# Two expert layers of a small vision tower walked token half by token half, unrolled, with gates per half and packed small loads

## The edit

Both expert layers take all experts of half 0 first and then all of half 1, with no hardware loops. The stages that only one half needs (normalise, transposes, split, logits, gates, beta term, statistics for the next layer) stand between units of the other half. The gates are made per half (`two_best` and `gates`; `biased_best` and `sigmoid_gates`), with an exponential as a power of e on GpSimd in place of ScalarE's Sigmoid and Exp. The eight weight splits of the first layer and the nine of the second are kept (the second's in four new buffers and in buffers of earlier layers). The sum `h` + bias for the GRU's residual, before two GpSimd operations, is made by a second addition per token tile on VectorE. Nine small loads become two (`rows`, `smalls`), and the weight loads are reordered. The attention does the scores of half 0 before the queries of half 1.

```diff
-        w1H = sb("w1H", [P, 3, P], F32R)
+        w1H = sb("w1H", [P, E0, P], F32R)
...
-        w13H = sb("w13H", [P, 3, 4, P], F32R)
+        w13_first = sb("w13_first", [P, 4, 2, 4 * P], F32R)
+        w13 += [w[:, :].rearrange("p (a c) n -> p a c n", a=2) for w in (w1H, w1L, GH, GL)]
...
+        def y0(u):
+            return bank[u % 3]
...
@@ GpSimd: order around the first layer
+            add_unit(0)
+            split_w1(6)
+            add_unit(1)
+            split_w1(7)
+            for u in range(2, 5):
+                add_unit(u)
+            gate_power(1, 1, 1)
+            for u in range(5, E0):
+                add_unit(u)
+            add_betas(0, E0)
+            add_unit(8)
+            add_unit(9)
+            root(4, 0)
+            add_unit(10)
+            derived_low(0, GH[:, 0:4], GL[:, 0:4])
+            add_unit(11)
+            add_unit(12)
             derived_low(1, GH[:, 4:8], GL[:, 4:8])
+            add_unit(13)
+            add_betas(1, 14)
+            g.wait_ge(h_done, 2)
+            add_unit(14)
             root(5, 1)
...
@@ TensorE
+            for u in range(U0):
+                w2_product(u)
+                if u == 2:
+                    transposes(3, 1)
+                if u + 2 < U0:
+                    if u + 2 == E0:
+                        x_ready(3)
+                    w1_product(u + 2)
+                if u == 5:
+                    logits(3, 1, m0_gate)
+                if u == 6:
+                    pe.wait_ge(gate_ev, 2)
+                    gates_across(0)
+                if u == 8:
+                    betas(0)
+                if u == 10:
+                    pe.wait_ge(bt_rdy, 1)
+                    gates_across(1)
+                if u == 12:
+                    betas(1)
+                if u == 13:
+                    transposes(4, 0)
...
-            betas(1)
-            transposes(4, 0)
-            pe.wait_ge(u_rdy, 2 * E0 + 4)
             x_ready(4)
             pe.wait_ge(der_lo, DERIVED)
-            q_project(0, [0, 1])
-            pe.wait_ge(last_added, 2 * HALVES)
-            q_project(0, [2, 3])
-            transposes(5, 1)
-            q_project(0, range(NH // 2, NH))
-            scores(0, 0)
-            r_project(0)
-            scores(0, 1)
+            pe.wait_ge(u_rdy, U0 - 2)
+            q_project(0, range(NH))
+            r_project(0)
+            scores(0, 0)
+            scores(0, 1)
+            transposes(5, 1)
             x_ready(5)
+            q_project(1, [0])
             r_project(1)
-            q_project(1, range(NH))
+            q_project(1, range(1, NH))
...
             x_ready(6)
-            w13_products(0, 0, 0)
-            transposes(7, 1)
+            w13_products(0)
+            logits(6, 0, m1_gate)
             pe.wait_ge(av_ev, 2 * HALVES)
-            w2_products(0, 0, 0)
-            logits(1, 0, m1_gate)
-            logits(1, 1, m1_gate)
-            x_ready(7)
-            w13_products(1, 0, 1)
+            w13_products(1)
+            for u in range(U1):
+                w2_products(u)
+                if u == 1:
+                    pe.wait_ge(gate_ev, 3)
+                    transposes(7, 1)
+                if u == 3:
+                    logits(7, 1, m1_gate)
+                if u + 2 < U1:
+                    if u + 2 == E1:
+                        x_ready(7)
+                        pe.wait_ge(gate_ev, 4)
+                    w13_products(u + 2)
...
@@ VectorE: the token stage, and the first layer
-                v.tensor_tensor(h[:, i], bank[4 + i % 2][:, 0:D], tok_b[:], ALU.add).then_inc(tok_ev, 1)
-                v.wait_ge(tok_ev, i + 1)
+                step(v.tensor_tensor(h[:, i], bank[4 + i % 2][:, 0:D], tok_b, ALU.add))
+                v.tensor_tensor(hb[:, i], bank[4 + i % 2][:, 0:D], tok_bo[:], ALU.add).then_inc(tok_ev, 1)
...
-            gru_chunk(0, 0, lambda: low_part(1, 1))
-            gru_chunk(0, 1)
-            gru_chunk(1, 0)
-            gru_chunk(1, 1)
-            residual(0, [bank[4], bank[4]], gru_out, 1, gru_hb, gru_ev)
-            residual(1, [bank[0], bank[1]], gru_out, 1, gru_hb, gru_ev, lambda: normalise(2, 0))
-            low_part(2, 0)
-            normalise(3, 1)
+            gru_chunk(0, 0)
+            gru_chunk(0, 1, lambda: low_part(1, 1))
+            residual(0, [bank[4], bank[4]], gru_out, 1, None, gru_ev)
+            gru_chunk(1, 0)
+            normalise(2, 0)
+            gru_chunk(1, 1, lambda: low_part(2, 0))
...
+            two_best(0)
+            gates(0)
+            residual(1, [bank[7], bank[7]], gru_out, 1, None, gru_ev)
+            for u in range(U0):
+                weigh(u)
+                if u == 0:
+                    normalise(3, 1)
+                if u == 2:
+                    low_part(3, 1)
+                if u == 4:
+                    two_best(1)
+                if u == 5:
+                    gates(1)
+                if u == 6:
+                    gates_out(0)
+                if u == 8:
+                    betas_out(0)
+                if u == 9:
+                    v.wait_ge(h_done, 1)
+                    half_stats(0)
+                if u == 10:
+                    normalise(4, 0)
+                    gates_out(1)
+                if u == 12:
+                    betas_out(1)
+                if u == 13:
+                    low_part(4, 0)
+
+            v.wait_ge(added, U0 - 1)
+            v.wait_ge(u_rdy, U0)
+            v.tensor_tensor(half(h, 1), half(h, 1), uu[:, (U0 - 1) % 2], ALU.add).then_inc(h_done, 1)
+            v.wait_ge(h_done, 3)
+            half_stats(1)
...
@@ VectorE: the second layer
             step(v.memset(comb1[:, 0], 1.0))
-            gated(0, 0, [0])
+            gated(0, [0])
             normalise(7, 1)
-            gated(0, 0, [1])
-            low_part(7, 1)
+            gated(0, [1])
+            biased_best(0)
+            gated(1)
+            sigmoid_gates(0)
+            for u in range(U1):
+                accumulate(u)
+                if u + 2 < U1:
+                    gated(u + 2)
+                if u == 1:
+                    low_part(7, 1)
+                if u == 4:
+                    biased_best(1)
+                if u == 6:
+                    sigmoid_gates(1)
```

More of the change, by code:

```diff
@@ L28 @@
+import math
 import concourse.bass as bass
@@ L295, in v3, with y1 @@
             return ap.rearrange("p (a b) -> p a b", b=n)
-        M0_LOADS, M1_LOADS = 6, 4
         DERIVED = 2
[L299 to L314, removed]
+        Q_BANKS, Z_BANKS = (4, 5, 1), (4, 5, 6, 7)
+        U0, U1 = HALVES * E0, HALVES * E1
+        def y0(u):
+            return bank[u % 3]
+        def y1(u, i):
+            if u == U1 - 1 and i >= 2:
+                return bank[0]
+            return bank[6 + (u % 2 if u >= E1 else 0)]
         @blk.sync
@@ L418, in _ @@
[L418 to L422, removed]
+            split_w1(0)
+            split_w1(1)
+            root(1, 1)
             root(2, 0)
             g.wait_ge(xn_rdy, 3)
-            derived_low(1, GH[:, 4:8], GL[:, 4:8])
[L426 to L447, removed]
@@ new lines, in _, with add_unit, add_betas @@
+            split_w1(3)
+            split_w1(4)
+            gate_power(0, 0, 1)
+            split_w1(5)
+            root(3, 1)
+            def add_unit(u):
+                hf = u // E0
+                g.wait_ge(u_rdy, u + 1)
+                if u % E0:
+                    g.wait_ge(added, u)
+                g.tensor_tensor(half(h, hf), half(h, hf), uu[:, u % 2], ALU.add).then_inc(added, 1)
+            def add_betas(hf, after):
+                g.wait_ge(bt_rdy, hf + 1)
+                g.wait_ge(added, after)
+                g.tensor_tensor(half(h, hf), half(h, hf), half(hb, hf), ALU.add).then_inc(h_done, 1)
@@ L607, in _ @@
-            with act.Fori(0, E0 // 2 - 2) as j:
-                m0_body(j, False)
-            m0_body(E0 // 2 - 2, False)
-            m0_body(E0 // 2 - 1, True)
+            relu(0)
+            relu(1)
+            act.wait_ge(small_mm, 1)
+            act.activation(att_small[:], bank[3][:, 0:3 * NH], ACT.Copy)
+            act.activation(att_ob[:], bank[3][:, D:2 * D], ACT.Copy).then_inc(small_ev, 1)
+            square(0)
+            w2_centre(2)
+            relu(2)
+            square(1)
@@ new lines, in _, with logits @@
+            for n in range(NH):
+                pe.matmul(bank[3][:, NH + n:NH + n + 1], wqT[:, n], att_b[:, 1, n:n + 1], start=True, stop=True)
+            pe.matmul(bank[3][:, 2 * NH:3 * NH], ones[:], bqk[:], start=True, stop=True)
+            for n in range(NH):
+                ins = pe.matmul(bank[3][0:1, 2 * D:3 * D], att_b[:, 2, n:n + 1], wo[:, n], start=n == 0,
+                                stop=n == NH - 1)
+            ins.then_inc(ob_mm, 1)
+            def logits(n, hf, weights):
+                pe.wait_ge(xt_rdy, n - 1)
@@ L813, in w2_product, with gates_across, betas @@
```

(119 more changed lines are left out.)

615 lines of the change are left out of this document (225 added, 390 removed).

## The computation

```python
h = tok(x)                                    # x patches @ W.T + b
h = h + gru(layernorm(h))                     # scan over the 16 tokens of an image
# first expert layer ("m0")
xf = layernorm(h)
logits = xf @ Wg;  topv, topi = top_k(logits, 2);  gate_w = softmax(topv)
hid = relu(xf @ W1[e] + b1[e])                # 8 experts, 128 -> 128
y = hid @ W2[e] + b2[e]                       # 128 -> 128
y = (y - mean) / sqrt(var + EPS) * gamma[e] + beta[e]
h = h + sum over the two chosen of gate_w * y
h = h + attention(layernorm(h))               # 8 heads, 16 tokens an image
# second expert layer ("m1"): shared expert e = 0 and 8 chosen by scores + biases
xt = layernorm(h)
p = sigmoid(top2(scores));  p = p / sum(p)    # chosen by top2(scores + biases)
y = (silu(xt @ w1[e]) * (xt @ w3[e])) @ w2[e] # 128 -> 256 -> 128
h = h + sum over e of comb[e] * y
```

## Where the time went without the edit

| | |
|---|---|
| median of three runs | 243.22 us (240.67 to 246.58) |
| profiled execution, its own time | 243.86 us |
| its span in the profile | 242.1 us |
| mean granted TensorE clock | 0.915 of full speed |
| TensorE matmuls busy | 216.0 us (89%) |
| VectorE busy | 149.9 us (62%) |
| ScalarE busy | 104.8 us (43%) |
| GpSimd busy | 69.2 us (29%) |

### One profiled run, no edit

How to read it: one execution, slowest core, us unless ns; L and a number is a source line. 1 busy time by engine, 2 the same in 40 slices (tenths; PEclk the granted TensorE clock), 3 DMA queues, 4 the chain that set the end, 5 groups by cost and what they waited for, 6 DMA issues and landing times.

```text
span 242.1 us, 4379 instructions
## 1 busy us (share of the span) xinstructions
PE 216.0 (89%) x1380; PEld 179.7 (74%) x1380; DVE 149.9 (62%) x483; ACT 104.8 (43%) x299; POOL 69.2 (29%) x86
## 2 busy tenths in 40 slices
PE   0999699799999998378998999798899999999994
PEld 0897588677776767165775989586789889889884
DVE  1286999414566777971966973758854654654654
ACT  0203847543898867237075562435121221221220
POOL 4224904301276862319600010102303303300000
PEclk9999979655999999559689999999999999999999
DMA  5899930000000000000000000000000000000003
GB/s 170 308 396 420 418 161 4 0 0 0 0 5 0 0 1 0 0 3 0 0 0 3 3 1 0 3 0 0 4 1 0 0 0 0 0 0 3 0 0 87
DMA packets 5169, 12.05 MB, mean 50 GB/s; under 512 B 1288, under 2 KB 2720, under 8 KB 4896
## 3 DMA queue, kind: packets, MB, share of 16 engines
q1 hardware_dynamic: 3952, 11.67, 12.5%
q10 hardware_dynamic: 1200, 0.17, 0.5%
HBM read 11.32 MB, written 0.52 MB: 49 GB/s over the span
## 4 chain that ended last, share of the span: by engine, by line
PE 71%; DVE 14%; issue 7%; ACT 2%; DMA 2%; POOL 2%; DVEq 0%; SPq 0%; POOLq 0%; ACTq 0%
PE bank L979 13%; PE bank L689 10%; PE bank L691 9%; PE bank L690 9%; PE bank L811 7%; PE bank L924 3%; PE bank L808 3%; PE bank L741 2%; DMA x_in<-in_x 2%; PE bank L718 2%; PE bank L787 2%; PE bank L892 2%; DVE xn L1043 2%; POOL rstd L384 2%; PE bank L912 1%
## 5 line engine op out<-in xcount | busy, mean ns | idle before, releaser
L660 ACT ACTIVATE gru<-bank 128x512 f32<-128x512 f32 x36 | 21.4, 598 | 54.6 <-PE bank L691 54.6
L979 PEld LDWEIGHTS bank<-m_w,gru 128*128 128x128 f32 x288 | 34.7, 192 | 1.5 <-issue 0.2
L979 PE MATMUL bank<-m_w,gru 128*128 (+1 forms) x288 | 34.9, 275 | 0.0
L1284 DVE TENSOR_TENSOR gru<-gru,bank 128x512 f32<-128x512 f32 x36 | 24.4, 685 | 12.6 <-PE bank L691 11.4
L689 PE MATMUL bank<-xH,w13H 128*128 128x512 f32 x72 | 29.8, 413 | 1.6 <-DVE gru L1284 1.6
L1295 DVE SCALAR_TENSOR_TENSOR h<-bank,comb,h 128x128 f32<-128x128 f32 x72 | 20.3, 343 | 17.5 <-PE bank L979 17.0
L691 PE MATMUL bank<-xH,w13L 128*128 128x512 f32 x72 | 28.4, 394 | 0.0
L690 PE MATMUL bank<-xL,w13H 128*128 128x512 f32 x72 | 28.1, 391 | 0.0
L433 POOL TENSOR_TENSOR h<-h,x_in 128x512 f32<-128x512 f32 x14 | 17.8, 1274 | 17.0 <-DVE x_in L1187 15.5
L384 POOL TENSOR_TENSOR rstd<-ve,expo 128x4 f32<-128x4 f32 x8 | 8.2, 1019 | 48.1 <-DVE ve L1026 48.1
L463 POOL TENSOR_TENSOR w13H<-m_w,zero 128x512 fp32r<-128x512 f32 x9 | 9.4, 1041 | 42.0 <-PE bank L691 42.0
(11 more groups left out here) (181 smaller groups left out, 406.3 us busy)
## 6 DMA issues: line engine op xcount, KB each, us to landing
x_in<-in_x SPq DMA_DIRECT2D x8, 384.0 KB, 8.3
m_w<-in_m_w SPq DMA_DIRECT2D x1, 2304.0 KB, 19.1
m_w<-in_m_w SPq DMA_DIRECT2D x1, 1152.0 KB, 20.8
m_w<-in_m_w SPq DMA_DIRECT2D x2, 512.0 KB
att_w<-in_wqT SPq DMA_DIRECT2D x1, 512.0 KB, 8.5
att_w<-in_wkT SPq DMA_DIRECT2D x1, 512.0 KB, 9.7
att_w<-in_wvT SPq DMA_DIRECT2D x1, 512.0 KB, 9.9
att_w<-in_wo SPq DMA_DIRECT2D x1, 512.0 KB, 11.1
```

The lines of the kernel that those rows point to most:

```text
L660: act.activation(sa[:, k % 3], bank[k % 3][:], ACT.Silu).then_inc(silu_rdy, 1)
L979: ins = pe.matmul(y1(k, i, last)[:, i * D:(i + 1) * D], hid1[:, k % 2, c, i * P:(i + 1) * P], m1_w2[:, bass.ds(e, 1), c].rearrange("p a d ...
L1284: v.tensor_tensor(hid1[:, k % 2, c], sa[:, r], bank[3 + r][:], ALU.mult).then_inc(hid1_rdy, 1)
```

## A guess before measuring

TensorE was taken to bound both expert layers, so gains come only from seams and clock: 8 + 4 + 1 + 3 - 3.4 = 12.6 us, giving about 230.5 us, between 222 and 239 us.

## Timing with the edit

The edit cost 8.1% of the run time.

The changed kernel takes 261.51 us (median of four runs, 259.4 to 262.94) against 242.49 us before (four runs): the ratio is 1.0805, with a 95% interval of 1.0688 to 1.0921. It is slower, by 19 us. The profiled execution took 262.94 us, its span is 261.2 us at a mean TensorE clock of 0.902.

The account below looks back on a forecast made before the run.

Parts of the forecast that it names:

- The step that failed: First expert layer: half 0 prepared behind half 1's units; inserted VectorE steps and three result banks charged 1 us of stalls.
- The way to a loss that I named: First layer: VectorE and GpSimd become the pace, weighings stall TensorE, clock halves; 10 us lost, 241 to 249 us; slower: chance 0.05.
- The gain at the seam: First expert layer to attention: 4 us of waits saved, about 4 more from matmuls no longer at half clock.
- The seam after the GRU: 46 to 56 us, at clock 0.50 with 1.9 us idle: 4 us gained, as small matmuls ahead stay.
- The attention: Stretch from 116 to 126 us, at clock 0.66: may give 1 us.
- The second layer: Second expert layer: loses waits for normalised tokens, 1.5 us, and for its gated product, 1.6 us; 3 us gained.
- The token stage: Token stage: eight more VectorE additions of 0.30 us on the chain cost 2.4 us.

## Review

### Why the prediction was wrong

I forecast 230.5 us and the kernel took 261.5: faster was forecast, slower came. In what follows a unit is one expert for one half of the tokens, and TensorE's second product of a unit is followed by VectorE's weighing of its result.

- **The main cause.** In the first expert layer TensorE stands three times, for 3.5, 2.8 and 3.6 us, at a small step of the other half (the transposes of half 1, and twice the beta term, which adds the experts' `beta` by the gates) whose input VectorE makes later in its own order, and then runs at a clock of 0.61, 0.51 and 0.50 for 4.1, 6.8 and 6.4 us. Moving four such steps by one or two places, with all work and all banks as they were, took the kernel from 261.5 to 250.3 us and the layer from 69.4 to 56.3 us. That is 11 of the 19 us. The second wait is mostly not of this kind: the next product would have had to wait for its result bank all the same, and with the steps moved a pause of 2.3 us stays there.
- **The second cause.** In the second expert layer GpSimd splits six weights while VectorE makes the gates of half 0. Small VectorE steps of 0.17 to 0.22 us take 0.96 to 1.16 us there, the chain 6.7 us instead of 2.4, and TensorE waits 5.1 us, with the clock at 0.50 for the 5.3 us behind it. With the splits put into the attention alone the kernel took 257.1 us, 4.4 us less. With both repairs, and one step of the attention reordered, it took 245.0 us, 1.2% more than the kernel before. The same hold-up is in the first layer: the normalising ahead of its first wait took 2.43 us beside GpSimd and 1.12 us without, so the first cause is not free of the second.
- **The step that failed.** The prediction had half 0 prepared behind the units of half 1, so that its queries follow at once, and charged 1 us of stalls for the steps put between the units. I compared VectorE's busy share (6.24 of 10 us before) with the work added and found that it fits. It does fit: VectorE was busy for 42.5 of the layer's 69.4 us, and for 41.2 of 56.3 with the steps moved. But what counts in engines that work in order is where each step stands in two orders at once. In place of 1 us, the layer got three waits of 9.9 us in all and an estimated 8.1 us of slow matmuls behind them. I had both orders in the diff: the gates of half 1 after weighing 5, the gates' copy after weighing 6, the beta term after second product 8. From that a wait could have been read.
- **The way to a loss that I named** was VectorE and GpSimd as the pace of the layer, 241 to 249 us. The direction was right and the clock as its amplifier too, but not the cause: the work is not too much, it is in the wrong place, and 249 us as the worst was too low. The three result banks instead of four, which I counted into the 1 us, were not the main cause: with four again the kernel took 263.4 us, and 249.3 instead of 250.3 us with the steps moved too. What a fourth bank alone is worth stays open, since in both runs the reciprocals went to SBUF for it and VectorE's step that reads them grew from 0.16 to as much as 1.27 us beside GpSimd.
- **The gain at the seam.** I counted 8 us at the seam from the first layer to the attention. The wait of 3.5 us before the transposes did go from there. But even with the steps moved, the first layer up to the first query takes 56.3 us against 56.6 before. TensorE is idle for 5.1 us of it instead of 6.7, partly at new waits for a weighing (3.0 us in four) and for ScalarE (1.5 us), and the clock is 0.87 on average instead of 0.80; against that, 3.8 us for half 1's GRU projection, at half clock, stand in this stretch now, and stood ahead of it before (2.1 us). The last 7 us up to the first query still run at half clock.
- **The seam after the GRU.** I counted 4 us. In the profiled executions the clock from 46 to 56 us is 0.50 before and after, and TensorE is busy for 8.13 and 8.54 us: nothing came. With the same steps ahead, though, that stretch ran at 0.66, 0.66, 0.67 and 0.92 in four of the six experiments, so this clock changes from one execution to the next or with the program, and the order of the change did not settle it. Why is open.
- **The attention.** A gain of 1 us from the clock was forecast, a loss of 1.8 us measured (46.3 to 48.1). The clock did rise, from 0.87 to 0.91 on average, but TensorE is idle for 6.4 us instead of 2.5. The longest of its waits, 2.9 us, is for the low part of half 1, which VectorE makes behind a maximum of half 0; with that order turned, together with the other repairs, this wait was 1.4 us and the attention took 50.6 us. What the rest is, was not tried apart.
- **The second layer.** 3 us were forecast from two waits, of 1.5 and 1.6 us, and both are gone after the change; the wait behind the gates covered them. With the splits moved the layer takes 88.3 us against 91.6 before, 3.3 us less. But that is not a gain of the kernel: with the splits in it the attention grows to 50.3 us, and the two stretches together take 138.6 us against 137.9 before.
- **The token stage.** 2.4 us were forecast for eight more additions. The sixth tile's addition came 2.9 us later (18.98 to 21.87 us), of which about 1 us is the first matmul's later start (6.39 to 7.34 us) and not the additions. Only 0.9 us of it was left at the first product of the layer, with the GRU projection of half 1 no longer ahead of it.

The Trainium skill says in "SBUF — State Buffer", section "SBUF: two separate sides", that VectorE and GpSimd share one pair of ports as an exclusive lock, which a VectorE operation needs for its whole length when it runs in a two-port mode, or when it has two SBUF inputs and the GpSimd operation reads SBUF. By that rule a short step started behind a GpSimd operation waits for its end, and the trace agrees: the steps of 0.96 to 1.16 us end within 0.1 us of GpSimd operations of 1.03 to 1.32 us. In the timeline the step that starts at 177.45 us ends at 178.59, and GpSimd's from 177.24 us ends at 178.54.

The Trainium skill, "TensorE: Matmul & The Clock Gate", Part 1, states of the clock that "the default state is throttled, and activity releases the throttle." The rows agree: after its pauses of 2.76 and 3.60 us TensorE works at 0.51 and 0.50 and is back near full clock about 7 us later (0.98 from 95.2 us on, 0.81 from 112.5 us on).

### What to carry to other kernels

When work of one part is put between the units of another, take each inserted step of an in-order engine and ask behind which step of the other engine its input stands; if that is not at least as far ahead as the units' own products need, put the step later. A step that nobody needs soon (the beta term here) should stand late: early, it can only stop the engine. Compare orders, not busy shares. Price a wait with the slow matmuls behind it: the three waits of 2.8 to 3.6 us here cost an estimated 1.5 to 2.2 times their length. And when a small operand is moved from a bank to SBUF, or small VectorE steps come to stand beside GpSimd work, look at their durations again.

### What the runs showed of the hardware that I had not expected

- The clock behind a pause is not given by its length alone. A pause of 2.3 us left it at 1.00 for the 12.5 us behind it in one execution; the same pause in another kernel of the series was followed by 12.4 us at 0.86. One of 2.8 us was followed by 6.8 us at 0.51, and 3 us in which TensorE worked for 1.08 us by 10.2 us at 0.50.
- VectorE steps on 128x8 or 128x32 elements (additions, products, a comparison, a cast) took 0.96 to 1.16 us beside GpSimd's 128x512 operations, against 0.17 to 0.22 us alone: five times their length or more. Reciprocals and a sum in the same chain kept their 0.16 to 0.20 us.
- The normalising of one half (four operations) took 3.01 us beside a GpSimd addition and a split, against 1.11 us alone.
- A product of 128x4 elements took 0.16 us in 16 of 16 cases with one input in a bank, and up to 1.27 us beside a GpSimd addition with both inputs in SBUF.
